# x of pairs 2 to 5 loaded earlier, a token norm moved from GpSimd to VectorE, half a product swapped at the end, and all engines' orders drawn anew

**Profiler page.** How to read it: one execution, slowest core, us unless ns; L and a number is a source line. 1 busy time by engine, 2 the same in 40 slices (tenths; PEclk the granted TensorE clock), 3 DMA queues, 4 the chain that set the end, 5 groups by cost and what they waited for, 6 DMA issues and landing times. The chain is left out here.

```text
span 1059.6 us, 23863 instructions
## 1 busy us (share of the span) xinstructions
PE 1023.9 (97%) x7586; PEld 885.2 (84%) x7586; DVE 512.2 (48%) x2672; ACT 499.3 (47%) x1838; POOL 308.5 (29%) x346
## 2 busy tenths in 40 slices
PE   8999999999999999999988999999999999999995
PEld 7878877877777777787877899999999999999995
DVE  4768797645545556799994222222221221221221
ACT  1999899411111128999980323323323323323321
POOL 3323445503232330115366112212212212122212
PEclk9999999999999999999999999999999999999998
DMA  9964001146666450058111999999999999999980
GB/s 325 395 235 155 12 28 42 53 93 179 182 172 161 134 172 5 2 206 349 39 37 33 362 313 325 312 309 325 303 314 322 303 309 323 306 311 328 308 264 11
DMA packets 167143, 221.39 MB, mean 209 GB/s; under 512 B 42305, under 2 KB 132505, under 8 KB 166544
## 3 DMA queue, kind: packets, MB, share of 16 engines
q1 hardware_dynamic: 151952, 207.21, 57.4%
q0 software_dynamic: 15104, 13.13, 4.8%
HBM read 186.83 MB, written 44.79 MB: 219 GB/s over the span
## 5 line engine op out<-in xcount | busy, mean ns | idle before, releaser
L1335 ACT ACTIVATE dhidT<-bank,b1T 128x128 f32<-128x128 f32 x512 | 145.9, 368 | 308.7 <-PE bank L1120 308.6
L1120 PE MATMUL bank<-probsT,arena 128*128 128x128 f32 x2048 | 239.2, 275 | 0.2 <-DVE probsT L1905 0.2
L1120 PEld LDWEIGHTS bank<-probsT,arena 128*128 128x128 f32 x2048 | 233.8, 192 | 0.5 <-DVE probsT L1905 0.4
L1133 PE MATMUL bank<-arena,dhidT 128*128 128x256 f32 x1024 | 231.5, 379 | 0.0
L1133 PEld LDWEIGHTS bank<-arena,dhidT 128*128 128x128 f32 x1024 | 189.7, 190 | 23.2
L782 POOL DMA_INDIRECT out<-probsT,slot_token x64 | 99.0, 1546 | 373.7 <-DMA out<-probsT,slot_token 294.8
L1196 ACT ACTIVATE probs<-probs,neg_max 128x128 f32<-128x128 f32 x512 | 198.4, 398 | 4.3 <-DVE neg_max L1450 4.3
L1923 DVE TENSOR_TENSOR probsT<-bank,b_wide 128x256 f32<-128x256 f32 x64 | 27.2, 425 | 346.5 <-PE bank L1133 346.5
L1450 DVE CUSTOM_DVE_ANT_0 probs<-bank,mask 128x128 f32<-128x128 f32 x512 | 115.4, 284 | 22.8 <-PE bank L857 22.6
L1196 ACT ACTIVATION_READ_ACCUMULATOR probs<-probs,neg_max 128x1 f32 x512 | 101.3, 198 | 0.0
L721 POOL DMA_INDIRECT rows<-ffn_in,scatter_i x80 | 80.6, 1007 | 36.3 <-issue 19.7
(11 more groups left out here) (169 smaller groups left out, 1403.4 us busy)
## 6 DMA issues: line engine op xcount, KB each, us to landing
arena<-L_ffn_w SPq DMA_DIRECT2D x128, 1024.0 KB, 7.2
rows<-zeros SPq DMA_DIRECT2D x13, 1024.0 KB, 12.1
arena<-L_ffn_w_gate_up SPq DMA_DIRECT2D x16, 704.0 KB, 4.4
drows<-rows SPq DMA_DIRECT2D x64, 132.0 KB, 7.6
early<-rows SPq DMA_DIRECT2D x64, 80.0 KB, 4.2
early<-x SPq DMA_DIRECT2D x8, 512.0 KB, 6.8
arena<-L_ffn_w_down SPq DMA_DIRECT2D x16, 256.0 KB, 4.4
results<-zeros SPq DMA_DIRECT2D x4, 1024.0 KB, 11.9
```

The lines of the kernel that those rows point to most:

```text
L1120: mm = pe.matmul(bank[2 + 2 * (u % 2) + half][:, jj * P:(jj + 1) * P], w1_sb[u][:, c, j * P:(j + 1) * P], drowsT[:, u % 2, c, :], start=c ...
L1133: last_ = pe.matmul(bank[6 + u % 2][:, 0:D], dhidT[:, u % 2, j, :], w2_sb[u][:, j, :], start=j == 0, stop=j == J1 - 1)
L1335: last_ = act.activation(dhidT[:, u % 2, j, :], bank[2 + 2 * (u % 2) + half][:, jj * P:(jj + 1) * P], ACT.Gelu, bias=b1T[:, j, bass.ds(e, 1)])
```

**Old kernel.**

| | before |
|---|---|
| time, median of 3 (us) | 1063.1 (1061.17 to 1063.24) |
| the profiled execution (us) / its span | 1061.32 / 1059.6 |
| TensorE busy | 1023.9 us, 97% |
| VectorE busy | 512.2 us, 48% |
| ScalarE busy | 499.3 us, 47% |
| GpSimd busy | 308.5 us, 29% |
| mean DMA rate | 209 GB/s |
| chain that ended last | TensorE 44% of the span, all else under 2% each |

**Reference program.**

```python
def _L0_tok_ref(hidden_states, conv_w, conv_b, ln_gamma, ln_beta):
    xb = hidden_states.reshape(B, L // STRIDE, STRIDE, D)
    x = jnp.einsum('btki,oik->bto', xb, conv_w) + conv_b
    x = x + xb.mean(axis=2)
    mu = x.mean(axis=-1, keepdims=True)
    var = jnp.mean(jnp.square(x - mu), axis=-1, keepdims=True)
    return (x - mu) * jax.lax.rsqrt(var + EPS) * ln_gamma + ln_beta
...
h = _L0_tok_ref(x, ...)
h = h + _L0_attn_ref(_layernorm(h), Wq, Wk, Wv, Wo)      # 16 heads of 16, window of 64
h = h + _L0_ffn_ref(_layernorm(h), ...)                  # 16 experts of 352, top 2, capacity; x + shared expert + experts
h = h + _L1_attn_ref(_layernorm(h), w_qkv, w_out)        # 16 heads of 16, causal
h = h + _L1_ffn_ref(_layernorm(h), ...)                  # 64 experts of 1024, top 3, capacity 128
return h
```

**Modification.**

- Loads: x of pair 2 is asked for ahead of b1T, x of pair 3 just after b1T and ahead of the router's and the second layer's weights; x of pair 4 before the first fill of zeros, x of pair 5 in the middle of it.
- Token norm: VectorE now does for all pairs what it did for pair 0, (x - mean) * gamma while the root is computed, then * root + beta. `scale_tokens`, `shift_tokens` and `add_input` leave GpSimd for VectorE; the separate `front_b` goes.
- Last expert of the second layer: its first product is split, and the second product of the expert before comes between the halves.
- TensorE's warm-up products ahead of the last pair's routing go from 14 to 4.
- The lists of all four engines and JOB_ORDER are in a new order.

```diff
+            load_x(2)
             sp.dma_start(b1T[:, :, :], a["L1_ffn_b1"]).then_inc(turned_in, 16)
+            load_x(3)
...
-            load_x(2)
+            load_x(4)
             sp.wait_ge(const_p, 3)
-            fill_zeros(rows0, fill0, 0, FILLS[0])
-            load_x(3)
+            fill_zeros(rows0, fill0, 0, FILLS[0] // 2)
+            load_x(5)
+            fill_zeros(rows0, fill0, FILLS[0] // 2, FILLS[0])
...
             for i in range(4, PAIRS):
-                load_x(i)
+                if i > 5:
+                    load_x(i)
...
-            def scale_tokens(i):
-
-                pool.wait_ge(L0.tok_normed, i + 1)
...
-                g.tensor_tensor(tok[:, :, :], tok[:, :, :], over(gamma[:, :], 1, [P, 2, D]), ALU.mult).then_inc(L0.tok_scaled, 1)
-
-            def shift_tokens(i):
-
-                pool.wait_ge(L0.tok_scaled, i)
-                g.tensor_tensor(h[:, bass.ts(i, 2), :], tok[:, :, :], over(beta[:, :], 1, [P, 2, D]), ALU.add).then_inc(L0.h_ready, 1)
...
-            def add_input(i):
-
-                pool.wait_ge(L0.ffn_ready, i + 1)
-                hp = h[:, bass.ts(i, 2), :]
-                g.tensor_tensor(hp, hp, ffn_in[:, i % BUFS, :, 0:D], ALU.add).then_inc(L0.input_added, 1)
...
-            project_out(L1, 7); keep_warm(14); turn_ffn_in(L1, 7); route(L1, 7); count(L1, 7); keep_warm(52)
...
+            turn_inverse(L1, 7); values(L1, 7, 1); project_out(L1, 7); count(L1, 6); keep_warm(4); turn_ffn_in(L1, 7)
+            route(L1, 7); count(L1, 7); keep_warm(52)
...
-            def first_product(i, v_):
+            def first_half(i, v_, half):
                 i, u = later(i, v_)
                 e = RING1 * i + u
-                pe.wait_ge(dx_free, e + 1)
-                pe.wait_ge(dw1_in[u], 16 * (i + 1))
+                if half == 0:
+                    pe.wait_ge(dx_free, e + 1)
+                    pe.wait_ge(dw1_in[u], 16 * (i + 1))
+                wait(pe, dh_done, 2 * e - 3 + half)
+                for jj in range(J1 // 2):
...
+                mm.then_inc(dh_full, 1)
+
+            def first_product(i, v_):
                 for half in range(2):
...
+                    first_half(i, v_, half)
...
+                    if last and u + 2 == RING1:
+                        first_half(i, u + 1, 0)
+                        second_product(i, u)
+                        first_half(i, u + 1, 1)
+                        continue
...
-            def front_b_fused():
-
-                dve.wait_ge(L0.moments_ready[2], 1)
+            def scale_tokens(i):
+
+                if i == 0:
+                    dve.wait_ge(dense_in, 48)
+                dve.wait_ge(L0.moments_ready[2], i + 1)
                 for t in range(2):
                     last = dve.scalar_tensor_tensor(out=tok[:, t, :], in0=tok[:, t, :], scalar=moments[:, 2, t, 0:1],
                                                     in1=gamma[:, :], op0=ALU.subtract, op1=ALU.mult)
-                last.then_inc(L0.tok_normed, 1)
-                dve.wait_ge(L0.tok_normed, 1)
-                dve.wait_ge(L0.rstd_ready[2], 1)
+                last.then_inc(L0.tok_scaled, 1)
+
+            def shift_tokens(i):
+
+                dve.wait_ge(L0.tok_scaled, i + 1)
+                dve.wait_ge(L0.rstd_ready[2], i + 1)
                 for t in range(2):
-                    last = dve.scalar_tensor_tensor(out=h_tile(0)(t), in0=tok[:, t, :], scalar=rstd[:, 2, t:t + 1],
+                    last = dve.scalar_tensor_tensor(out=h_tile(i)(t), in0=tok[:, t, :], scalar=rstd[:, 2, t:t + 1],
                                                     in1=beta[:, :], op0=ALU.mult, op1=ALU.add)
                 last.then_inc(L0.h_ready, 1)
 
-            def front_b(i):
-                ln_apply(L0, 2, i, lambda t: tok[:, t, :], lambda t: tok[:, t, :], L0.tok_normed)
+            def add_input(i):
+
+                dve.wait_ge(L0.ffn_ready, i + 1)
+                hp = h[:, 2 * i:2 * i + 2, :]
+                dve.tensor_tensor(hp, hp, ffn_in[:, i % BUFS, :, 0:D], ALU.add).then_inc(L0.input_added, 1)
```

More of the change, by code:

```diff
@@ L379, in build @@
[L379 to L388, removed]
@@ new lines, in build @@
+            (0, 2, CONV1), (0, 2, CONV0), (0, 1, TURN), (0, 0, PROBS + 0), (0, 0, PROBS + 1), (0, 1, K), (0, 0, PROBS + 2),
+            (0, 3, CONV1), (0, 0, PROBS + 3), (0, 1, Q), (0, 0, PROBS + 5), (0, 0, PROBS + 6), (0, 3, CONV0),
+            (0, 0, PROBS + 7), (0, 0, PROBS + 4), (0, 1, V), (0, 2, TURN), (0, 1, PROBS + 1), (0, 0, INVERSE),
+            (0, 1, PROBS + 0), (0, 4, CONV1), (0, 1, PROBS + 2), (0, 2, Q), (0, 2, K), (0, 1, PROBS + 3), (0, 4, CONV0),
+            (0, 1, PROBS + 5), (0, 1, PROBS + 6), (0, 1, PROBS + 7), (0, 1, PROBS + 4), (0, 0, OUT), (0, 2, V),
@@ new lines, in build @@
+            (1, 0, Q), (1, 0, V), (1, 1, TURN), (2, 5, SHARED_DOWN), (2, 6, GATE_UP + 2), (2, 7, GATE_UP + 0),
+            (2, 7, GATE_UP + 1), (1, 1, K), (1, 0, PROBS + 1), (1, 1, Q), (2, 6, SHARED_DOWN), (1, 0, PROBS + 0),
+            (1, 0, PROBS + 2), (1, 0, PROBS + 3), (1, 0, PROBS + 4), (1, 0, PROBS + 5), (1, 0, PROBS + 7), (1, 0, PROBS + 6),
+            (1, 1, V), (1, 2, TURN), (1, 1, PROBS + 1), (1, 1, PROBS + 2), (1, 1, PROBS + 3), (1, 0, INVERSE),
+            (1, 1, PROBS + 0), (1, 2, K), (1, 2, Q), (2, 7, GATE_UP + 2), (1, 0, OUT), (1, 0, TURN_FFN), (1, 1, PROBS + 4),
@@ new lines, in _ @@
+            scores(L0, 1, 0); turn_probs(L0, 0, 1, 1); turn_probs(L0, 0, 1, 2); conv(3, 0); turn_probs(L0, 0, 1, 3)
+            turn_probs(L0, 0, 1, 0); project_v(L0, 1); scores(L0, 1, 1); values(L0, 0, 1); turn_normed(L0, 2)
+            turn_probs(L0, 1, 0, 1); turn_inverse(L0, 0); turn_probs(L0, 1, 0, 0); conv(4, 1); turn_probs(L0, 1, 0, 2)
+            project_qk(L0, 2, 0); project_qk(L0, 2, 1); turn_probs(L0, 1, 0, 3); conv(4, 0); turn_probs(L0, 1, 1, 1)
+            scores(L0, 2, 0); values(L0, 1, 0); turn_probs(L0, 1, 1, 2); turn_probs(L0, 1, 1, 3); turn_probs(L0, 1, 1, 0)
@@ new lines, in _ @@
+            project_out(L0, 0); project_v(L0, 2); values(L0, 1, 1); turn_inverse(L0, 1); turn_normed(L0, 3)
+            turn_probs(L0, 2, 0, 2); scores(L0, 2, 1); project_qk(L0, 3, 1); project_qk(L0, 3, 0); turn_probs(L0, 2, 0, 0)
+            turn_probs(L0, 2, 0, 1); conv(5, 1); turn_probs(L0, 2, 0, 3); turn_ffn_in(L0, 0); scores(L0, 3, 0); values(L0, 2, 0)
+            route(L0, 0); turn_probs(L0, 2, 1, 1); turn_probs(L0, 2, 1, 2); conv(5, 0); turn_probs(L0, 2, 1, 0)
+            project_out(L0, 1); turn_probs(L0, 2, 1, 3); project_v(L0, 3); turn_normed(L0, 4); values(L0, 2, 1)
@@ new lines, in _ @@
+            project_qk(L0, 5, 1); conv(6, 1); turn_probs(L0, 4, 0, 3); turn_probs(L0, 4, 0, 2); project_qk(L0, 5, 0)
+            count(L0, 1); turn_probs(L0, 4, 1, 0); values(L0, 4, 0); scores(L0, 5, 0); turn_probs(L0, 4, 1, 1)
+            turn_ffn_in(L0, 2); turn_probs(L0, 4, 1, 2); turn_probs(L0, 4, 1, 3); project_out(L0, 3); conv(7, 0)
+            values(L0, 4, 1); scores(L0, 5, 1); project_v(L0, 5); conv(7, 1); turn_probs(L0, 5, 0, 0); turn_probs(L0, 5, 0, 1)
+            turn_normed(L0, 6); turn_inverse(L0, 4); route(L0, 2); turn_probs(L0, 5, 0, 3); turn_probs(L0, 5, 0, 2)
@@ new lines, in _ @@
+            turn_probs(L0, 7, 1, 1); turn_probs(L0, 7, 1, 3); turn_probs(L0, 7, 1, 2); turn_inverse(L0, 7); count(L0, 5)
+            values(L0, 7, 1); route(L0, 6); project_out(L0, 7); shared_gate_up(1, 1); shared_gate_up(1, 2); sum_router()
+            turn_ffn_in(L0, 7); count(L0, 6); shared_gate_up(2, 0); route(L0, 7); shared_gate_up(2, 1); count(L0, 7)
+            shared_down(1); shared_gate_up(2, 2); shared_gate_up(3, 1); shared_gate_up(3, 0); shared_gate_up(3, 2)
+            shared_down(2); shared_down(3); gate_up(0, 0); gate_up(0, 1); gate_up(0, 2); gate_up(1, 0); down(0, 0)
@@ new lines, in _ @@
+            gate_up(14, 2); down(13, 2); gate_up(15, 0); gate_up(15, 1); gate_up(15, 2); down(14, 0); down(14, 1); down(14, 2)
+            down(15, 0); down(15, 1); down(15, 2); shared_gate_up(4, 1); shared_gate_up(4, 0); shared_gate_up(4, 2)
+            shared_gate_up(5, 1); shared_gate_up(5, 0); shared_down(4); shared_gate_up(5, 2); shared_gate_up(6, 0)
+            turn_normed(L1, 0); shared_gate_up(6, 1); project_qk(L1, 0, 1); project_qk(L1, 0, 0); project_v(L1, 0)
+            scores(L1, 0, 0); turn_normed(L1, 1); shared_down(5); shared_gate_up(6, 2); shared_gate_up(7, 0)
@@ new lines, in _ @@
+            project_qk(L1, 2, 0); shared_gate_up(7, 2); scores(L1, 2, 0); project_out(L1, 0); values(L1, 1, 0)
+            turn_ffn_in(L1, 0); turn_probs(L1, 1, 1, 0); shared_down(7); turn_probs(L1, 1, 1, 2); turn_probs(L1, 1, 1, 1)
+            scores(L1, 2, 1); turn_probs(L1, 1, 1, 3); turn_normed(L1, 3); project_v(L1, 2); values(L1, 1, 1)
+            turn_probs(L1, 2, 0, 1); turn_inverse(L1, 1); route(L1, 0); project_qk(L1, 3, 1); project_qk(L1, 3, 0)
```

(136 more changed lines are left out.)

632 lines of the change are left out of this document (242 added, 390 removed).

**Effect.** New time over old: 1.0033, so close to no change.

The changed kernel took 1065.22 us (median of 13 runs, 1063.9 to 1068.26) where the kernel before, measured beside it, took 1061.53 (median of 13, 1060.62 to 1063.33): a ratio of 1.0033, 95% interval 1.0024 to 1.0042. It is slower by 0.33%, about 3.7 us.

The account below looks back on a forecast made before the run. TensorE, busy 97% of the span, was taken to bound almost all of the kernel. The terms 1.1 + 0.3 + 1 + 1 = 3.4 us off 1063.1 gave 1059.7 us, range 1054 to 1065.

Parts of the forecast that it names:

- End of the kernel: Last store: its wait for the store before it to land goes, so it waits for its own data; about 1.1 us saved.
- Fewer warm-up products: Routing chain before the second layer's experts: fewer warm-up products, which cover a norm, save 0.3 us or nothing.
- Shorter norm chain: Token norm leaving GpSimd: latency falls by perhaps 2 us a pair, worth about 1 us once, at the start.
- earlier x with new lists: Earlier loads of x and the new order of the lists, put together at 1 us, of uncertain sign.
- The strongest way to the other side: First layer: fuller VectorE hands row maxima late to full ScalarE, stretching it 4 to 6 us; 1066; slower overall 0.19.
- can save only idle time: Whole kernel: ScalarE loses no work, TensorE only ten warm-up products, so only TensorE's some 36 us idle can be saved.

**Why the prediction was wrong.**

**What decided the measured outcome.** The prediction was 3.4 us faster, 1059.7 us, range 1054 to 1065; the kernel became 3.7 us slower, 1065.22 against 1061.53. In the first layer's expert stage the new order of VectorE's list takes the slots of experts 11, 12 and 13 too early. (An expert's slots are its row codes and gates, which a transfer brings from memory.) VectorE runs its list in order, so it stood waiting 5.0, 3.2 and 5.1 us for slots not yet landed while evictions that TensorE needed were queued behind. The stage grew from 153.7 to 166.6 us, 12.9 us. With these three entries alone put back late, the changed kernel took 1053.76 us instead of 1065.22, 0.9933 of the time before; with the same entries and that of expert 10 put early in the kernel before, that took 1072.89 us, 1.0114 of it. Without this one flaw the change would have made the kernel 0.67% faster.

**How 8.5 us of waiting become 13.** TensorE's waits in the stage are 8.5 us in three gaps, plus 0.5 elsewhere. Most of the rest is the clock. Windows of the kernel after around the first and third gap (start:end, length, busy by engine, then the granted TensorE clock as the third number from the end):

```profile
300.00:305.00 5.00, 5.00 (x28) 3.79 (x25) 1.99 (x9) 0.94 (x2) 0.00 (x0) 1.00 0.80 238
305.00:310.00 5.00, 1.34 (x5) 0.59 (x4) 2.22 (x10) 0.44 (x1) 0.00 (x0) 1.00 0.34 46
310.00:315.00 5.00, 4.94 (x22) 3.42 (x24) 1.64 (x4) 0.00 (x0) 1.95 (x2) 0.66 0.08 30
...
330.00:335.00 5.00, 2.75 (x11) 1.71 (x9) 1.18 (x7) 0.44 (x1) 0.00 (x0) 1.00 0.58 133
335.00:340.00 5.00, 3.96 (x9) 3.06 (x10) 3.22 (x8) 0.00 (x0) 2.02 (x3) 0.51 0.06 26
340.00:345.00 5.00, 5.00 (x31) 3.31 (x30) 1.98 (x4) 0.57 (x1) 0.84 (x1) 0.80 0.43 122
```

A gap of 3.7 us and one of 3.3 us were each followed by a spell at 0.5, the lower of the two levels (1.2 against 2.4 GHz); the gap of 1.5 us was not. TensorE's busy time in the stage is 157.56 us against 152.27 with the three entries late, 5.3 more for the same products. Idle 8.7 more and busy 5.3 more make the 14.0 us between 166.6 and 152.6. Of the 5.3, the groups of products in the two spells account for 4.6 (four gate and up products took 2.34 us in each spell, 1.31 us after the short gap); 0.7 is not placed. The Trainium skill, "TensorE: Matmul & The Clock Gate", section "HAM oscillation — how this bites in real kernels", prices the lower level at the throttled time times one minus 1.2/2.4. By that rule the windows give (1 - 0.66) x 5 + (1 - 0.51) x 5 + (1 - 0.80) x 5 = 5.2 us, near the 5.3; but this counts about a microsecond at 335 to 336 us in which TensorE stood idle and lost nothing to the clock.

**The sum, term by term.**

- End of the kernel, 1.1 us expected, since the last store waited for the store before it to land: right. From the first row transpose of the second layer's experts to the end takes 475.1 to 475.3 us in the three traces with the old end (the kernel before, and that with the norm moved alone or with the slots early) and 474.0 to 474.1 in the four with the new one: 1.0 to 1.3 us, and the last store is released by its own data. No run changed the end alone.
- Fewer warm-up products, 0 to 0.3 us: nothing. From the last pair's output product to its last count takes 10.35 us before and 10.47 after. The router's product comes 2.0 us sooner behind the output product, but then VectorE waits for the root of the norm, and TensorE's wait for the count grows from 2.9 to 5.1 us. The stage around it, from the last expert product of the first layer to the second layer's first row transpose, is 0.7 us shorter, but over all runs it takes 207.4 to 208.3 us with the new lists and 208.1 to 208.3 with the old ones, so this is no clear gain.

```profile
572.44 0.48 DVE L1502 SCALAR_TENSOR_TENSOR logits<-bank,rstd,rb 128x64 f32<-128x64 f32 x2 [1.01 <-POOL rstd L698]
...
576.66 0.23 PE L922 MATMUL bank<-chosen,before 128*128 128x64 bf16 x1 [5.06 <-DVE chosen L1567]
```

- Shorter norm chain, 1 us, and earlier x with new lists, 1 us of uncertain sign: mis-sized. The first layer's experts start 5.3 us sooner (217.2 against 222.5), 6.2 with the three entries late (216.3). With the norm then put back on GpSimd in the otherwise new lists they start at 222.9 us, and the kernel takes 1059.92 us, 6.2 more than with it on VectorE; with the norm on VectorE in the old lists they start at 222.7 and the time is 1.0012 of before. So neither the move nor the new lists start the experts sooner alone; only together do they. With the old loads of x in the new lists the experts start at 217.7, so most of it does not come from the loads. I valued the shorter chain by one pair at the start. That it recurs in each pair, and that an in-order list turns it into time only if the entries behind it are drawn closer, fits these runs but was not shown pair by pair.
- The strongest way to the other side was that VectorE, 12 us fuller, delivers the row maxima late and stretches the first layer: it did not happen. At 30 to 200 us VectorE is busy 141.40 us against 135.39, 6 us more, and ScalarE's wait for the maxima in the first layer is 2.7 us against 3.6. The time that this way gave, 1066, is close to the measured one by chance: the loss came from another stage. The 12 us themselves were right for the moved work: its groups on VectorE grow by 12.4 us (the first two of the rows below, x2 before, by 6.1 and 6.0, adding the input by 5.4, less 5.1 for the subtraction). But VectorE's total grew by only 4.5 us, from 512.2 to 516.7, since other instructions of it got shorter.

```profile
L1407 DVE SCALAR_TENSOR_TENSOR early<-early,moments,gamma 128x256 f32<-128x256 f32 x16 | 7.0, 478 | 0.2
L1416 DVE SCALAR_TENSOR_TENSOR h<-early,rstd,beta 128x256 f32<-128x256 f32 x16 | 6.9, 475 | 1.4 <-POOL rstd L698 1.4
```

**The step that failed.** The prediction said that the change "can save only idle time", put the earlier loads and the new order of the lists together at 1 us of uncertain sign, and looked for a loss only in the first layer's attention. It never looked at the expert stage, where TensorE had no idle time at all (153.7 of 153.7 us busy at 222.5 to 376.2): a stage with nothing to gain was one in which a redrawn list could only lose. In the two traces the other stages save 7.3 us (5.3, 0.7, 1.3) and this one loses 12.9, which makes the 5.6 us between the spans; by the medians the net loss is 3.7.

What stays open: the three entries were moved together, so the share of each is read from the trace alone; the end, the warm-up products and the adding of the input on VectorE were not tried alone; and whether another order with the norm on GpSimd could start the experts at 217 us is not known.

**What to carry to other kernels.**

When static per-engine lists are redrawn, go through every entry whose input comes by DMA and compare its place with the place of the request: on an in-order engine one early entry stops everything behind it, and the profile shows it as that engine's waits for DMA rising (here 0.9 to 17.3 us), not as a busier queue. Look hardest at the stages where the bounding engine has no idle time. A shorter dependent chain and the lists drawn for it belong together: here the norm moved alone measured 1.0012 of the time before, the new lists without it 0.9981, both together 0.9933 (these last two with the three entries late).

**What the hardware showed unexpectedly.**

- The cost of a stall of TensorE grew by more than half through the clock: 8.7 us of added idle time brought 5.3 us of slower products. Gaps of 3.7 and 3.3 us were followed by 1.2 GHz, a gap of 1.5 us was not. With the slots put early in the kernel before, one gap of 5.7 us and two short ones (1.8 and 1.3 us) made 8.8 us idle and only 2.2 us more busy time.
- GpSimd's elementwise work made some of VectorE's instructions longer. In the kernel before, the one below took 1.24 us beside two additions of GpSimd and ended as they did; the same line has a median of 0.18 us, and with these additions on VectorE its longest is 0.19 us. With the norm moved to VectorE in the old lists, the other groups on VectorE fell by 4.8 us. VectorE reading PSUM (the row maxima) kept its 0.28 us beside the same work.

```profile
167.98 2.49 POOL L729 TENSOR_TENSOR h<-h,ffn_in 128x512 f32<-128x512 f32 x2
169.26 1.24 DVE L1581 TENSOR_TENSOR chosen<-both,chosen 128x16 bf16<-128x16 bf16 x1
```

- Adding the input over 128x512, which took GpSimd 1.27 us, takes VectorE 0.68 us (4.1 us for 6).

```profile
L1424 DVE TENSOR_TENSOR h<-h,ffn_in 128x512 f32<-128x512 f32 x6 | 4.1, 676 | 0.0
```

The Trainium skill, "Trainium Architecture — The Big Picture", section "The five engines, in one table", says that streaming elementwise work is twice as slow on GpSimd as on VectorE. This trace shows a factor of 1.9.
